# Expert layer 1 with the weights as the stationary operand, in a graph network and mixture-of-experts kernel

## The chip, the cores and the metric

The kernel runs on one core of one Trainium2 chip. The metric is the device time of one execution in microseconds (us), the median of several runs. Every profile below is one execution of the program, recorded by the hardware profiler. Short names of the engines: PE is TensorE (its weight loads are listed apart, as PEld), DVE is VectorE, ACT is ScalarE, POOL is GpSimd, SP is SyncE, which here only issues DMAs. A name with a q behind it (ACTq, SPq) is an instruction of that engine's queue that is not counted as busy time.

## What is computed

The input is a matrix x of 6250 nodes by 256 features and a list of 206,250 edges. First come a layer norm and two graph convolutions (each: a product with a 256x256 matrix, a sum over the edges, relu, batch norm). Then comes the part in which the change lies, a mixture of 16 experts in which every row takes its best two:

```
gate_logits = x @ gate_w + gate_b
topk_vals, topk_idx = jax.lax.top_k(gate_logits, K)          # K = 2 of E = 16
topk_w = jax.nn.softmax(topk_vals, axis=-1)
h = jax.nn.relu(jnp.einsum('bsh,ehf->bsef', x, w1) + b1)     # 256 -> 512
expert_out = jnp.einsum('bsef,efh->bseh', h, w2) + b2        # 512 -> 256
sel = jnp.take_along_axis(expert_out, topk_idx[:, :, :, None], axis=2)
moe = jnp.sum(topk_w[..., None] * sel, axis=2)
y = x + moe
```

The last step is a layer norm of y with a scale and a shift. All of it is in float32.

## The kernel before

The program runs its stages one after another, with a barrier of all engines between them: edges, input, counts and first sums, second convolution, gate, routing (`route_stage`), experts (`expert_stage`), and the final norm (`combine_stage`). The change lies in `expert_stage` alone.

The routing stage sorts the 12,500 pairs of a row and an expert by expert and cuts them into MT = 114 tiles of 128 slots. All slots of a tile have one expert, whose number stands in `m.expert`; `m.source` holds the row that each slot reads, `m.target` the row to which its result is added. All weights of layer 1 lie in SBUF as `m.ew1` (from the gate stage on), and those of layer 2 in four pieces `m.ew2[0..3]`, of which the last is loaded at the start of the expert stage (L1669).

For each tile the expert stage does the following. POOL gathers 128 rows with their weights into `xe` (L1678, two buffers). PE transposes them in two pieces (L1700), and ACT copies the result into `xeT` (L1741). PE multiplies layer 1 with `xeT` stationary and the expert's 512 columns moving (L1717), so that slots lie on partitions and hidden features in columns; ACT copies that to `hid` (L1754, one buffer); PE transposes `hid` in four pieces (L1707); DVE adds the bias of layer 1, which lies in columns, and applies the relu piece by piece into `hidT` (L1772, one buffer). PE multiplies layer 2 with `hidT` stationary (L1729). ACT has put the bias of layer 2 times the slot's weight into `ye` (L1749); it takes it from `bias_rows`, a copy of all 16 biases on all partitions that the ACT queue loads when the stage starts (L1735, 2 MB). DVE adds the product times the weight (L1765), and POOL adds the rows to the result in HBM (L1688). DVE also works out the weight of each slot from `xe` (L1779, `token_weight`).

The order on each engine is written out by hand, in a loop over t. In turn t, PE does the transposes of tile t, the four transposes of tile t-2, layer 1 of tile t-1 and layer 2 of tile t-2. ACT does the copy of tile t, the bias of tile t-2 and the copy of tile t-1. DVE does the sum of tile t-3, the relu of tile t-2 and the weight of tile t. POOL issues the gather of tile t+1 and the sum of tile t-3. The gather of a tile waits until the tile two before it has been read from `xe` by both of its readers, the transposes of PE and the weight of DVE:

```python
wait(pool, s_xt, t - XE + 1)     # XE = 2
wait(pool, s_ws, t - XE + 1)
```

A product of float32 operands appears on PE as two records of a weight load and two of a matmul, a transpose as one of each. Thus a tile has 2 + 4 transposes, 2 products of 512 columns (4 records, L1717) and 4 products of 256 columns (8 records, L1729).

Of the kernel before, what the change touches and what calls it, by code (L numbers as in the profile page):

```python
# [30 lines left out]
ACT = mybir.ActivationFunctionType  # L31
AX = mybir.AxisListType

P = 128
N = 6250
D = 256
# [20 lines left out]
NE = 16  # L57
FF = 512
GOOD, BAD = 0, 1
MT = -(-(2 * N + (P - 1) * NE) // P)  # L60
# [275 lines left out]
def wait(engine, sem, value):  # L336

    if not isinstance(value, int) or value > 0:
        engine.wait_ge(sem, value)  # L339
# [1302 lines left out]


def expert_stage(nc, m, ew2, eb2):
    XE, YE = 2, 3
    with ExitStack() as ctx:
        sem = m.sem

        def sb(name, shape, n, dt=F32):
            return [ctx.enter_context(nc.sbuf_tensor(f"{name}{i}", shape, dt)) for i in range(n)]  # L1650

        def ps(name):
            return [ctx.enter_context(nc.psum_tensor(f"{name}{i}", [P, 512], F32)) for i in range(2)]

        xe, xT, ye = sb("xe", [P, RW], XE), sb("xeT", [P, 2, P], 2), sb("ye", [P, D], YE)
        hid, hT = sb("hid", [P, FF], 1)[0], sb("hidT", [P, 4, P], 1)[0]
        wsel = sb("token_weight", [P, 1], 4)
        b2 = sb("bias2_rows", [P, NE, D], 1)[0]
        xps, hps, tps, yps = ps("xe_ps"), ps("hid_ps"), ps("hidT_ps"), ps("ye_ps")
        s_in, s_sum = [sem(f"xe_in{i}") for i in range(XE)], [sem(f"ye_summed{i}") for i in range(YE)]  # L1660
        s_xt, s_xc, s_h, s_hid, s_ht, s_hc, s_y, s_yb, s_yc, s_ws, s_w2, s_b2 = (sem(n) for n in (
            "xe_transposed", "xeT_copied", "hid_ready", "hid_copied", "hid_transposed", "hidT_copied", "ye_ready", "ye_bias_ready", "ye_copied",
            "token_weight_ready", "expert_weights2_in", "bias2_in"))

        with nc.Block() as block:
            @block.sync
            def _(sp):
                sp.wait_ge(s_in[1], 16)
                sp.dma_start(m.ew2[3][:], ew2[:, 3 * P:4 * P, :].rearrange("e p f -> p e f")).then_inc(s_w2, 16)  # L1669
                sp.wait_ge(s_w2, 16)  # L1670
                sp.wait_ge(m.s_weights2, 48)

# [20 lines left out]
            @block.tensor  # L1693
            def _(pe):
                for t in range(MT + 2):
                    if t < MT:
                        pe.wait_ge(s_in[t % XE], 16 * (t // XE + 1))
                        wait(pe, s_xc, t - 1)
                        for c in range(2):
                            last = pe.transpose(xps[t % 2][:, c * P:(c + 1) * P], xe[t % XE][:, c * P:(c + 1) * P], m.ident[:])  # L1700
                        last.then_inc(s_xt, 1)
                    if 0 <= t - 2 < MT:
                        a = t - 2
                        pe.wait_ge(s_hid, a + 1)
                        wait(pe, s_hc, a - 1)
                        for c in range(4):
                            last = pe.transpose(tps[a % 2][:, c * P:(c + 1) * P], hid[:, c * P:(c + 1) * P], m.ident[:])  # L1707
                        last.then_inc(s_ht, 1)
                    if 0 <= t - 1 < MT:
                        a = t - 1  # L1710
                        if a == 0:
                            pe.wait_ge(m.s_weights, 32)
                        e = pe.value_load(m.expert[0:1, a:a + 1], min_val=0, max_val=NE - 1)
                        pe.wait_ge(s_xc, a + 1)
                        wait(pe, s_hid, a - 1)
                        for k in range(2):
                            last = pe.matmul(hps[a % 2][:], xT[a % 2][:, k, :], m.ew1[:, k, bass.ds(e, 1), :].rearrange("p o f -> p (o f)"),  # L1717
                                             start=(k == 0), stop=(k == 1))
                        last.then_inc(s_h, 1)
                    if 0 <= t - 2 < MT:  # L1720
                        a = t - 2
                        if a == 0:
                            pe.wait_ge(m.s_weights2, 48)
                            pe.wait_ge(s_w2, 16)
                        e = pe.value_load(m.expert[0:1, a:a + 1], min_val=0, max_val=NE - 1)
                        pe.wait_ge(s_hc, a + 1)
                        wait(pe, s_yc, a - 1)
                        for k in range(4):
                            last = pe.matmul(yps[a % 2][:, 0:D], hT[:, k, :], m.ew2[k][:, bass.ds(e, 1), :].rearrange("p o f -> p (o f)"),  # L1729
                                             start=(k == 0), stop=(k == 3))  # L1730
                        last.then_inc(s_y, 1)

            @block.scalar
            def _(act):
                act.dma_start(b2[:].rearrange("p e n -> p (e n)"),  # L1735
                              eb2.rearrange("e n -> (e n)").rearrange("(a n) -> a n", a=1).to_broadcast([P, NE * D])).then_inc(s_b2, 16)
                for t in range(MT + 2):
                    if t < MT:
                        act.wait_ge(s_xt, t + 1)
                        wait(act, s_h, t - 1)  # L1740
                        act.activation(xT[t % 2][:].rearrange("p c n -> p (c n)"), xps[t % 2][:, 0:D], ACT.Copy).then_inc(s_xc, 1)  # L1741
                    if t >= 2:
                        a = t - 2
                        if a == 0:
                            act.wait_ge(s_b2, 16)
                        e = act.value_load(m.expert[0:1, a:a + 1], min_val=0, max_val=NE - 1)
                        act.wait_ge(s_ws, a + 1)
                        wait(act, s_sum[a % YE], 16 * (a // YE))
                        act.activation(ye[a % YE][:].unsqueeze(1), b2[:, bass.ds(e, 1), :], ACT.Copy, scale=wsel[a % 4][:]).then_inc(s_yb, 1)  # L1749
                    if 1 <= t <= MT:  # L1750
                        a = t - 1
                        act.wait_ge(s_h, a + 1)
                        wait(act, s_ht, a)
                        act.activation(hid[:], hps[a % 2][:], ACT.Copy).then_inc(s_hid, 1)  # L1754

            @block.vector
            def _(dve):
                for t in range(MT + 3):
                    if 0 <= t - 2 < MT:
                        e = dve.value_load(m.expert[0:1, t - 2:t - 1], min_val=0, max_val=NE - 1)  # L1760
                    if t >= 3:
                        a = t - 3
                        dve.wait_ge(s_y, a + 1)
                        dve.wait_ge(s_yb, a + 1)
                        dve.scalar_tensor_tensor(out=ye[a % YE][:], in0=yps[a % 2][:, 0:D], scalar=wsel[a % 4][:], in1=ye[a % YE][:],  # L1765
                                                 op0=ALU.mult, op1=ALU.add).then_inc(s_yc, 1)
                    if 0 <= t - 2 < MT:
                        a = t - 2
                        dve.wait_ge(s_ht, a + 1)
                        wait(dve, s_y, a)  # L1770
                        for c in range(4):
                            last = dve.tensor_scalar(hT[:, c, :], tps[a % 2][:, c * P:(c + 1) * P], m.b1t[:, bass.ds(e * 4 + c, 1)], 0.0,  # L1772
                                                     ALU.add, ALU.max)
                        last.then_inc(s_hc, 1)
                    if t < MT:
                        dve.wait_ge(s_in[t % XE], 16 * (t // XE + 1))
                        wait(dve, s_yc, t - 3)
                        wait(dve, s_yb, t - 3)
                        dve.scalar_tensor_tensor(out=wsel[t % 4][:], in0=xe[t % XE][:, D + 1:D + 2], scalar=m.second[:, t:t + 1],  # L1779
                                                 in1=xe[t % XE][:, D:D + 1], op0=ALU.mult, op1=ALU.add).then_inc(s_ws, 1)  # L1780
# [206 lines left out]
```

## Time and profile before

| | us |
|---|---|
| median of three runs | 2335.11 |
| lowest and highest of them | 2331.08, 2336.82 |
| span of the profiled execution | 2334.8 |
| of it, first to last layer 2 sum of the expert stage (L1765) | 1788.1 to 2251.1 |
| TensorE busy, share of the span | 86% |

The profiled execution's own time is its span, 2334.8 us, within 0.4 us of the median. The stages before the experts take 1766 us of it, and the final norm runs from about 2257 us to the end.

### The profile page before, as it was taken

The numbers are of one execution on the slowest core, as the hardware profiler recorded it, in microseconds if no ns is written. First come the engines' busy times: TensorE is split into PE (matmuls) and PEld (weight loads), VectorE is DVE, ScalarE is ACT, GpSimd is POOL, SyncE is SP. The second block draws the span as 40 slices with busy tenths as digits, with TensorE's granted clock in tenths as the row PEclk, the third lists the DMA queues.
The fourth block names the chain that finished last, engine by engine and source line by source line (L and its number), as shares of the span: only waits on it lengthen the run. The fifth ranks groups of instructions, "written<-read, shape, count | busy, mean of one in ns | idle before, by whom it ended". The sixth has DMA issues, their size and how long they took to land. (4 is left out here: it accounts for less than half of the span.)

```text
span 2334.8 us, 38181 instructions
## 1 busy us (share of the span) xinstructions
PE 2008.8 (86%) x11502; PEld 1553.6 (67%) x11502; DVE 1205.3 (52%) x2929; ACT 1076.2 (46%) x1754; POOL 479.4 (21%) x411
## 2 busy tenths in 40 slices
PE   1689999999999998799999999965527999999950
PEld 1467777777777776678888888854425666666630
DVE  6676777676777774622222222224473444444448
ACT  0357777777777775722223222214412333333324
POOL 5650000000000000000000000003323666666634
PEclk9989999999999999899999999987858999999985
DMA  3332111111111111422222222218583444444458
GB/s 97 82 126 85 64 62 64 55 59 62 64 64 50 64 62 67 128 94 88 85 80 80 80 80 83 86 50 293 166 204 106 65 64 66 66 66 64 65 112 254
DMA packets 135580, 213.39 MB, mean 91 GB/s; under 512 B 19551, under 2 KB 112093, under 8 KB 135349
## 3 DMA queue, kind: packets, MB, share of 16 engines
q1 hardware_dynamic: 105980, 160.25, 21.1%
q0 software_dynamic: 25056, 40.61, 9.9%
q10 hardware_dynamic: 4440, 11.31, 1.4%
q8 instruction: 46, 0.75, 0.1%
q14 instruction: 58, 0.47, 0.1%
HBM read 124.33 MB, written 94.22 MB: 94 GB/s over the span
## 5 line engine op out<-in xcount | busy, mean ns | idle before, releaser
L683 PE MATMUL sum_ps_b<-h,counts 128*128 128x512 f32 x2401 | 654.1, 408 | 0.0
L1166 PE MATMUL sum_ps_p<-h,wide 128*128 128x512 f32 x2401 | 559.2, 393 | 8.6 <-DVE wide L1100 8.6
L1166 PEld LDWEIGHTS sum_ps_p<-h,wide 128*128 128x128 f32 x2401 | 448.8, 189 | 100.9 <-DVE wide L1100 9.0
L683 PEld LDWEIGHTS sum_ps_b<-h,counts 128*128 128x128 f32 x2401 | 423.8, 189 | 71.9
L706 ACT ACTIVATE counts<-group_ps 128x784 fp32r<-128x784 f32 x392 | 323.9, 826 | 202.2 <-PE group_ps L674 202.1
L1248 POOL MEMSET gate_w_sb<- 128x256 f32 x1 | 0.3, 307 | 1405.2 <-POOLq L332 1405.2
L636 DVE TENSOR_TENSOR lo_onehot<-iota,loT 128x1024 bf16<-128x1024 f16 x392 | 267.5, 682 | 0.0
L674 PEld LDWEIGHTS group_ps<-key_onehot,lo_onehot 128*128 128x128 bf16 x3136 | 177.0, 116 | 101.0 <-issue 83.4
L674 PE MATMUL group_ps<-key_onehot,lo_onehot 128*128 128x98 bf16 x3136 | 227.6, 215 | 5.8 <-DVE lo_onehot L636 5.8
L1729 PEld LDWEIGHTS ye_ps<-ew,hidT 128*128 128x128 f32 x912 | 168.6, 190 | 78.5 <-issue 60.8
L630 DVE TENSOR_TENSOR key_onehot<-key_table,keyT 128x784 bf16<-128x784 f16 x392 | 218.0, 556 | 3.3 <-PE group_ps L674 2.3
L1717 PE MATMUL hid_ps<-ew,xeT 128*128 x456 | 218.1, 601 | 0.1
L1729 PE MATMUL ye_ps<-ew,hidT 128*128 x912 | 215.5, 379 | 1.4 <-DVE hidT L1772 1.4
L714 ACT ACTIVATE count_bytes<-counts 128x768 uint8<-128x768 f32 (+1 forms) x245 | 209.9, 858 | 0.0
L1688 POOL DMA_INDIRECT moe_sums<-ye,slot_target x114 | 182.0, 1596 | 132.7 <-DVE ye L1765 132.7
L540 DVE SCALAR_TENSOR_TENSOR z_p<-sum_ps_p,dis,low_p 128x256 f32<-128x256 f32 x49 | 23.7, 484 | 343.2 <-ACT low_p L534 343.2
L534 ACT ACTIVATE low_p<-sum_ps_p,dis 128x256 f32<-128x256 f32 x49 | 23.3, 475 | 341.4 <-PE sum_ps_p L1166 341.4
L1765 DVE SCALAR_TENSOR_TENSOR ye<-ye_ps,token_weight,ye 128x256 f32<-128x256 f32 x114 | 55.1, 483 | 239.2 <-PE ye_ps L1729 239.2
L1772 DVE TENSOR_SCALAR hidT<-hidT_ps,b_columns 128x128 f32<-128x128 f32 x456 | 128.4, 344 | 40.1 <-PE hidT_ps L1707 40.0
L1678 POOL DMA_INDIRECT xe<-token_rows,slot_source x114 | 112.5, 987 | 119.2 <-POOLq L332 60.3
L1741 ACT ACTIVATE xeT<-xe_ps 128x256 f32<-128x256 f32 x114 | 43.8, 384 | 166.6 <-PE xe_ps L1700 166.6
L1754 ACT ACTIVATE hid<-hid_ps 128x512 f32<-128x512 f32 x114 | 68.1, 597 | 113.3 <-PE hid_ps L1717 113.3
(244 smaller groups left out, 2063.1 us busy)
## 6 DMA issues: line engine op xcount, KB each, us to landing
counts<-count_bytes SPq DMA_DIRECT2D x49, 784.0 KB, 3.3
bytes_in<-counts SPq DMA_DIRECT2D x49, 784.0 KB, 4.4
y_parts<-moe_sums SPq DMA_DIRECT2D x48, 256.0 KB, 3.5
ew<-in_L_ffn_w ACTq DMA_DIRECT2D x2, 4096.0 KB, 30.2
ew<-in_L_ffn_w SPq DMA_DIRECT2D x4, 2048.0 KB, 17.6
moe_sums<-zero_row POOLq DMA_DIRECT2D x1, 6784.0 KB, 22.6
z_t<-zt_b SPq DMA_DIRECT2D x49, 128.0 KB, 1.7
zt_in<-z_t SPq DMA_DIRECT2D x49, 128.0 KB, 2.2
```

The lines of the kernel that those rows point to most:

```text
L630: dve.tensor_tensor(out[:], m.iota2[:].unsqueeze(1).to_broadcast([P, 4, KEYS, 2]), column.rearrange("p (g c) -> p g c", g=4).unsqueeze(2). ...
L636: dve.tensor_tensor(out[:], m.iota4[:].unsqueeze(1).to_broadcast([P, 2, P, 4]), column.rearrange("p (g c) -> p g c", g=2).unsqueeze(2).to_ ...
L674: last = pe.matmul(group_ps[q % RING][:, 4 * g + c, 0:KEYS], lo1[q % AHEAD][:, g, :, c], key1[q % AHEAD][:, 2 * g + c // 2, :, c % 2], sta ...
L683: last = pe.matmul(s.sum_ps[1 - r][:], counts[1 - r][:, h, :], m.h[:, h, :, :].rearrange("p a d -> p (a d)"), start=(h == 0), stop=(h == N ...
L706: act.activation(counts[r][:, :, q * 16:(q + 1) * 16].rearrange("p h (v d) -> p h v d", d=BD), group_ps[q % RING][:, :, 0:KEYS].rearrange( ...
L714: act.activation(bytes_[1 - r][:, first:end, :], counts[1 - r][:, first:end, :].bitcast(F32), ACT.Copy).then_inc(s_byte, 1)
L1166: last = pe.matmul(s.sum_ps[r][:], counts[r][:, h, :], m.h[:, h, :, :].rearrange("p a d -> p (a d)"), start=(h == 0), stop=(h == NT - 1))
L1678: pool.indirect_dma_start(out=xe[t % XE][:], out_offset=None, in_=m.rows, in_offset=bass.IndirectOffsetOnAxis(ap=m.source[:, t:t + 1], axi ...
L1688: pool.indirect_dma_start(out=m.acc, out_offset=bass.IndirectOffsetOnAxis(ap=m.target[:, a:a + 1], axis=0), in_=ye[a % YE][:], in_offset=N ...
L1717: last = pe.matmul(hps[a % 2][:], xT[a % 2][:, k, :], m.ew1[:, k, bass.ds(e, 1), :].rearrange("p o f -> p (o f)"), start=(k == 0), stop=(k ...
L1729: last = pe.matmul(yps[a % 2][:, 0:D], hT[:, k, :], m.ew2[k][:, bass.ds(e, 1), :].rearrange("p o f -> p (o f)"), start=(k == 0), stop=(k = ...
L1772: last = dve.tensor_scalar(hT[:, c, :], tps[a % 2][:, c * P:(c + 1) * P], m.b1t[:, bass.ds(e * 4 + c, 1)], 0.0, ALU.add, ALU.max)
```

## The change

In the expert stage, layer 1 is computed transposed. The weights of the tile's expert are the stationary operand, and `xeT` is the moving one, so that the product comes out with hidden features on partitions, as layer 2 wants it. For each of the four blocks of 128 hidden features there are two products of 128 columns. The copy to `hid` and the four transposes of it are gone, and DVE's relu reads the product itself. Since the expert's number is only known at run time, ACT copies the 256x512 weights of the tile into `tile_w1` (two buffers), from which PE takes them at fixed addresses; PE no longer reads the expert's number for layer 1. ACT's wait for the weights of layer 1 takes the place of PE's. `hidT` now has two buffers. The bias of layer 2 is loaded by the SP queue for each tile, from the row of its expert in HBM to all partitions (128 KB, three buffers), instead of once for all experts. DVE handles the relu of tile t-1 in turn t, where it handled tile t-2 before.

```diff
 def _(sp):
+    def load_bias(t):
+        e = sp.value_load(m.expert[0:1, t:t + 1], min_val=0, max_val=NE - 1)
+        wait(sp, s_yb, t - BE + 1)
+        sp.dma_start(b2[t % BE][:], eb2[bass.ds(e, 1), :].to_broadcast([P, D])).then_inc(s_b2[t % BE], 16)
+
+    load_bias(0)
     sp.wait_ge(s_in[1], 16)
     sp.dma_start(m.ew2[3][:], ew2[:, 3 * P:4 * P, :].rearrange("e p f -> p e f")).then_inc(s_w2, 16)
+    for t in range(1, MT):
+        load_bias(t)
...
 def _(pe):
-    if 0 <= t - 2 < MT:
-        a = t - 2
-        pe.wait_ge(s_hid, a + 1)
+    if 0 <= t - 1 < MT:
+        a = t - 1
+        pe.wait_ge(s_w1, a + 1)
+        pe.wait_ge(s_xc, a + 1)
         wait(pe, s_hc, a - 1)
         for c in range(4):
-            last = pe.transpose(tps[a % 2][:, c * P:(c + 1) * P], hid[:, c * P:(c + 1) * P], m.ident[:])
-        last.then_inc(s_ht, 1)
-    if 0 <= t - 1 < MT:
-        a = t - 1
...
-        for k in range(2):
-            last = pe.matmul(hps[a % 2][:], xT[a % 2][:, k, :], m.ew1[:, k, bass.ds(e, 1), :].rearrange("p o f -> p (o f)"),
-                             start=(k == 0), stop=(k == 1))
+            for k in range(2):
+                last = pe.matmul(hps[a % 2][:, c * P:(c + 1) * P], w1[a % 2][:, k, c * P:(c + 1) * P], xT[a % 2][:, k, :],
+                                 start=(k == 0), stop=(k == 1))
         last.then_inc(s_h, 1)
...
 def _(act):
-    act.dma_start(b2[:].rearrange("p e n -> p (e n)"),
-                  eb2.rearrange("e n -> (e n)").rearrange("(a n) -> a n", a=1).to_broadcast([P, NE * D])).then_inc(s_b2, 16)
+    act.wait_ge(m.s_weights, 32)
     for t in range(MT + 2):
         if t < MT:
+            e = act.value_load(m.expert[0:1, t:t + 1], min_val=0, max_val=NE - 1)
+            wait(act, s_h, t - 1)
+            act.activation(w1[t % 2][:].unsqueeze(2), m.ew1[:, :, bass.ds(e, 1), :], ACT.Copy).then_inc(s_w1, 1)
             act.wait_ge(s_xt, t + 1)
-            wait(act, s_h, t - 1)
             act.activation(xT[t % 2][:].rearrange("p c n -> p (c n)"), xps[t % 2][:, 0:D], ACT.Copy).then_inc(s_xc, 1)
...
-        if 1 <= t <= MT:
-            a = t - 1
-            act.wait_ge(s_h, a + 1)
-            wait(act, s_ht, a)
-            act.activation(hid[:], hps[a % 2][:], ACT.Copy).then_inc(s_hid, 1)
...
 def _(dve):
-    if 0 <= t - 2 < MT:
-        a = t - 2
-        dve.wait_ge(s_ht, a + 1)
-        wait(dve, s_y, a)
+    if 0 <= t - 1 < MT:
+        a = t - 1
+        dve.wait_ge(s_h, a + 1)
+        wait(dve, s_y, a - 1)
         for c in range(4):
-            last = dve.tensor_scalar(hT[:, c, :], tps[a % 2][:, c * P:(c + 1) * P], m.b1t[:, bass.ds(e * 4 + c, 1)], 0.0,
+            last = dve.tensor_scalar(hT[a % 2][:, c, :], hps[a % 2][:, c * P:(c + 1) * P], m.b1t[:, bass.ds(e * 4 + c, 1)], 0.0,
                                      ALU.add, ALU.max)
         last.then_inc(s_hc, 1)
```

One turn of PE's queue in the middle of the expert stage, before; L1713 and L1725 read the expert's number, `ISA` and `REGISTER_ALU` work out addresses, and `ew_0` to `ew_3` are the pieces of layer 2:

```order
L1700 MATMUL xe_ps<-ident,xe 128x128 x2
L1707 MATMUL hidT_ps<-ident,hid 128x128 x4
L1713 TENSOR_LOAD tile_expert
L1713 ISA x2
L1717 ISA
L1717 MATMUL hid_ps<-ew,xeT 128x512
L1717 ISA
L1717 MATMUL hid_ps<-ew,xeT 128x512
L1725 TENSOR_LOAD tile_expert
L1725 ISA x2
L1729 ISA
L1729 MATMUL ye_ps<-ew_0,hidT 128x256
```

The same turn of PE's queue after; the transposes of `xe` are now L1708, and `tile_w` is the copied weights:

```order
L1708 MATMUL xe_ps<-ident,xe 128x128 x2
L1717 MATMUL hidT_ps<-xeT,tile_w 128x128 x8
L1725 TENSOR_LOAD tile_expert
L1725 ISA x2
L1729 ISA
L1729 MATMUL ye_ps<-ew_0,hidT 128x256
```

Four transposes, two products of 512 columns and one reading of the expert's number have become eight products of 128 columns; layer 2 stands unchanged behind them.

One turn of ACT's queue at the same place, before:

```order
L1741 ACTIVATE xeT<-xe_ps 128x256
L1746 TENSOR_LOAD tile_expert
L1746 ISA x2
L1749 ISA
L1749 ACTIVATE ye<-bias_rows,token_weight 128x256
L1754 ACTIVATE hid<-hid_ps 128x512
```

And after:

```order
L1738 TENSOR_LOAD tile_expert
L1738 ISA x2
L1740 ISA
L1740 ACTIVATE tile_w<-ew 128x1024
L1742 ACTIVATE xeT<-xe_ps 128x256
L1748 ACTIVATE ye<-tile_bias,token_weight 128x256
```

A copy of 512 columns from PSUM at the end of the turn has become a copy of 1024 columns at its head, and the reading of the expert's number has moved from the bias to that copy. POOL's queue keeps its order.

## Rows read from the trace of the kernel before

**Rows 1.** Stage windows, expert stage: us and instructions of each engine, granted clock, DMA share, GB/s
```profile
1788.10:2251.60 463.50, 461.49 (x2026) 320.16 (x2024) 196.24 (x677) 166.88 (x336) 288.05 (x222) 1.00 0.42 64
```
**Rows 2.** Timeline, one steady turn: start us, us, engine, line, tiles, count [idle before]
```profile
1902.75 0.38 PE L1700 MATMUL xe_ps<-ident,xe 128*128 128x128 f32 x2
...
1902.96 0.48 DVE L1765 SCALAR_TENSOR_TENSOR ye<-ye_ps,token_weight,ye 128x256 f32<-128x256 f32 x1 [2.08 <-PE ye_ps L1729]
1902.97 0.60 PE L1707 MATMUL hidT_ps<-ident,hid 128*128 128x128 f32 x4
...
1903.41 1.88 PE L1717 MATMUL hid_ps<-ew,xeT 128*128 x4
1903.72 1.60 POOL L1688 DMA_INDIRECT moe_sums<-ye,slot_target  x1 [1.11 <-DVE ye L1765]
1903.72 1.13 DVE L1772 TENSOR_SCALAR hidT<-hidT_ps,b_columns 128x128 f32<-128x128 f32 x4 [0.28 <-PE hidT_ps L1707]
...
1904.77 0.21 DVE L1779 SCALAR_TENSOR_TENSOR token_weight<-xe,slot_is_second 128x1 f32<-128x1 f32 x1
...
1905.13 1.89 PE L1729 MATMUL ye_ps<-ew,hidT 128*128 x8
1905.33 0.60 ACT L1754 ACTIVATE hid<-hid_ps 128x512 f32<-128x512 f32 x1 [0.95 <-PE hid_ps L1717]
1905.73 0.99 POOL L1678 DMA_INDIRECT xe<-token_rows,slot_source  x1 [0.41 <-issue]
...
1906.86 0.38 PE L1700 MATMUL xe_ps<-ident,xe 128*128 128x128 f32 x2
```
**Rows 3.** Timeline, gate stage: products of 128 columns, 128x128 weights
```profile
1643.12 1.06 PE L1320 MATMUL gate_ps<-gate_w_sb,xnT 128*128 128x128 f32 x8
...
1644.02 0.60 PE L1330 MATMUL xn_t_ps<-ident,xn 128*128 128x128 f32 x4
```
**Rows 4.** One line's instructions: L1320, duration in ns min/median/max
```profile
L1320 PEld LDWEIGHTS gate_ps<-gate_w_sb,xnT x196: 186/192/338, 1587.0 to 1686.9; 128*128 128x128 f32 x196
```
**Rows 5.** One line's instructions: the gathers L1678, issue to landing
```profile
DMA to landing us min/median/max: 2.7/2.9/6.8
```
**Rows 6.** Timeline, start of the expert stage
```profile
1766.53 0.35 ACTq L1735 DMA_DIRECT2D bias_rows<-in_L_ffn_b  x1
1767.25 1.08 POOL L1678 DMA_INDIRECT xe<-token_rows,slot_source  x1 [60.29 <-POOLq L332]
1768.63 0.95 POOL L1678 DMA_INDIRECT xe<-token_rows,slot_source  x1 [0.30 <-issue]
1774.21 0.51 DVE L1779 SCALAR_TENSOR_TENSOR token_weight<-xe,slot_is_second 128x1 f32<-128x1 f32 x2 [8.71 <-DMA xe<-token_rows,slot_source]
...
1774.49 0.38 SPq L1669 DMA_DIRECT2D ew<-in_L_ffn_w  x1
...
1775.48 3.78 PE L1717 MATMUL hid_ps<-ew,xeT 128*128 x4
...
1784.28 0.21 DVE L1779 SCALAR_TENSOR_TENSOR token_weight<-xe,slot_is_second 128x1 f32<-128x1 f32 x1
...
1785.24 0.95 POOL L1678 DMA_INDIRECT xe<-token_rows,slot_source  x1 [7.86 <-DVE token_weight L1779]
...
1786.20 1.89 PE L1729 MATMUL ye_ps<-ew,hidT 128*128 x8
```
**Rows 7.** One line's instructions: the load L1669, issue to landing
```profile
DMA to landing us min/median/max: 9.1/9.1/9.1
```
**Rows 8.** DMA issues: out<-in, count, KB each, median us to landing
```profile
gamma_sb<-in_L_ffn_gamma SPq DMA_DIRECT2D x1, 128.0 KB, 4.7
```
**Rows 9.** Timeline, the last layer 2 sum but one
```profile
2247.21 0.48 DVE L1765 SCALAR_TENSOR_TENSOR ye<-ye_ps,token_weight,ye 128x256 f32<-128x256 f32 x1 [2.21 <-PE ye_ps L1729]
```
**Rows 10.** One line's instructions: L1765, its first and last start
```profile
L1765 DVE SCALAR_TENSOR_TENSOR ye<-ye_ps,token_weight,ye x114: 482/483/485, 1788.1 to 2251.1; 128x256 f32<-128x256 f32 x114
```
**Rows 11.** One line's instructions: ACT's scaled copies of the routing stage
```profile
L1603 ACT ACTIVATE rest<-one,row_plus x7: 1055/1057/1057, 1736.6 to 1759.5; 128x912 bf16<-128x912 bf16 x7
```

More of the change, by code:

```diff
@@ L1644, in expert_stage @@
 def expert_stage(nc, m, ew2, eb2):
-    XE, YE = 2, 3
+    XE, YE, BE = 2, 3, 3
     with ExitStack() as ctx:
@@ L1655, in expert_stage @@
         xe, xT, ye = sb("xe", [P, RW], XE), sb("xeT", [P, 2, P], 2), sb("ye", [P, D], YE)
-        hid, hT = sb("hid", [P, FF], 1)[0], sb("hidT", [P, 4, P], 1)[0]
+        hT, w1 = sb("hidT", [P, 4, P], 2), sb("tile_w1", [P, 2, FF], 2)
         wsel = sb("token_weight", [P, 1], 4)
[L1658 to L1663, printed above, removed]
+        b2 = sb("tile_bias2", [P, D], BE)
+        xps, hps, yps = ps("xe_ps"), ps("hidT_ps"), ps("ye_ps")
+        s_in, s_sum, s_b2 = ([sem(f"{name}{i}") for i in range(n)] for name, n in (("xe_in", XE), ("ye_summed", YE), ("tile_bias2_in", BE)))
+        s_xt, s_xc, s_h, s_hc, s_y, s_yb, s_yc, s_ws, s_w1, s_w2 = (sem(n) for n in (
+            "xe_transposed", "xeT_copied", "hidT_ready", "hidT_copied", "ye_ready", "ye_bias_ready", "ye_copied",
+            "token_weight_ready", "tile_w1_copied", "expert_weights2_in"))
         with nc.Block() as block:
@@ L1701, in _ @@
                         last.then_inc(s_xt, 1)
-                    if 0 <= t - 2 < MT:
-                        a = t - 2
-                        pe.wait_ge(s_hid, a + 1)
+                    if 0 <= t - 1 < MT:
+                        a = t - 1
+                        pe.wait_ge(s_w1, a + 1)
+                        pe.wait_ge(s_xc, a + 1)
                         wait(pe, s_hc, a - 1)
                         for c in range(4):
-                            last = pe.transpose(tps[a % 2][:, c * P:(c + 1) * P], hid[:, c * P:(c + 1) * P], m.ident[:])
-                        last.then_inc(s_ht, 1)
-                    if 0 <= t - 1 < MT:
-                        a = t - 1
[L1711 to L1715, printed above, removed]
-                        for k in range(2):
-                            last = pe.matmul(hps[a % 2][:], xT[a % 2][:, k, :], m.ew1[:, k, bass.ds(e, 1), :].rearrange("p o f -> p (o f)"),
-                                             start=(k == 0), stop=(k == 1))
+                            for k in range(2):
+                                last = pe.matmul(hps[a % 2][:, c * P:(c + 1) * P], w1[a % 2][:, k, c * P:(c + 1) * P], xT[a % 2][:, k, :],
+                                                 start=(k == 0), stop=(k == 1))
                         last.then_inc(s_h, 1)
@@ L1728, in _ @@
                         for k in range(4):
-                            last = pe.matmul(yps[a % 2][:, 0:D], hT[:, k, :], m.ew2[k][:, bass.ds(e, 1), :].rearrange("p o f -> p (o f)"),
+                            last = pe.matmul(yps[a % 2][:, 0:D], hT[a % 2][:, k, :], m.ew2[k][:, bass.ds(e, 1), :].rearrange("p o f -> p (o f)"),
                                              start=(k == 0), stop=(k == 3))
@@ L1743, in _ @@
                         a = t - 2
-                        if a == 0:
-                            act.wait_ge(s_b2, 16)
-                        e = act.value_load(m.expert[0:1, a:a + 1], min_val=0, max_val=NE - 1)
+                        act.wait_ge(s_b2[a % BE], 16 * (a // BE + 1))
                         act.wait_ge(s_ws, a + 1)
                         wait(act, s_sum[a % YE], 16 * (a // YE))
-                        act.activation(ye[a % YE][:].unsqueeze(1), b2[:, bass.ds(e, 1), :], ACT.Copy, scale=wsel[a % 4][:]).then_inc(s_yb, 1)
-                    if 1 <= t <= MT:
-                        a = t - 1
-                        act.wait_ge(s_h, a + 1)
-                        wait(act, s_ht, a)
-                        act.activation(hid[:], hps[a % 2][:], ACT.Copy).then_inc(s_hid, 1)
+                        act.activation(ye[a % YE][:], b2[a % BE][:], ACT.Copy, scale=wsel[a % 4][:]).then_inc(s_yb, 1)
             @block.vector
@@ L1758, in _ @@
                 for t in range(MT + 3):
-                    if 0 <= t - 2 < MT:
-                        e = dve.value_load(m.expert[0:1, t - 2:t - 1], min_val=0, max_val=NE - 1)
+                    if 0 <= t - 1 < MT:
+                        e = dve.value_load(m.expert[0:1, t - 1:t], min_val=0, max_val=NE - 1)
                     if t >= 3:
@@ L1766, in _ @@
                                                  op0=ALU.mult, op1=ALU.add).then_inc(s_yc, 1)
-                    if 0 <= t - 2 < MT:
-                        a = t - 2
-                        dve.wait_ge(s_ht, a + 1)
-                        wait(dve, s_y, a)
+                    if 0 <= t - 1 < MT:
+                        a = t - 1
+                        dve.wait_ge(s_h, a + 1)
+                        wait(dve, s_y, a - 1)
                         for c in range(4):
-                            last = dve.tensor_scalar(hT[:, c, :], tps[a % 2][:, c * P:(c + 1) * P], m.b1t[:, bass.ds(e * 4 + c, 1)], 0.0,
+                            last = dve.tensor_scalar(hT[a % 2][:, c, :], hps[a % 2][:, c * P:(c + 1) * P], m.b1t[:, bass.ds(e * 4 + c, 1)], 0.0,
                                                      ALU.add, ALU.max)
```

## The prediction

> **What bounds the kernel now.** I read the stage windows first. In the expert stage PE is busy for 461.5 of 463.5 us at a granted clock of 1.00 (2.4 GHz), while DVE has 196 us, ACT 167 us, POOL 288 us, and the DMA engines are busy 0.42 of the time [rows 1]. "Busy" could hide gaps, so I read one steady turn in order of time. The transposes of `xe` start at 1902.75 and again at 1906.86, a turn of 4.11 us; over the 111 turns that are alike I use 4.10, by the first and the last sum (below). The starts inside the turn are 0.22, 0.44 and 1.72 us apart, and 1.73 us from layer 2 to the next turn [rows 2]. So a tile costs 0.22 (two transposes) + 0.44 (four transposes, 0.11 each) + 1.72 (layer 1) + 1.73 (layer 2) = 4.11 us, with no hole. Everything else fits beside it, but not by much everywhere: the gather that starts at 1905.73 fetches the tile whose transposes begin at 1902.75 + 8.2 = 1910.95. It lands 2.9 us after its start [rows 5], at 1908.6, so 2.3 us early.
>
> **What PE gains per tile.** The four transposes go: −0.44 us. Layer 1's four records of 512 columns (1.72 us, or 0.43 each) become sixteen of 128 columns. The columns are the same in number: four records of 512 or sixteen of 128 are 2048 either way, and by columns alone that is 16 × 0.43/4 = 1.72 us. But each record now needs a weight load of its own of 128x128, four times as many as before. The trace has exactly this form, in the gate product: float32, 128x128 weights, 128 columns, each weight used once. Eight such records start at 1643.12 and the next group starts at 1644.02, which is 0.1125 us for each [rows 3], although each of their loads is recorded at 0.19 us [rows 4]. So loads overlap each other and the matmuls, and I take 16 × 0.1125 = 1.80 us, +0.08 against now. Bounds: 1.72 us (columns alone) and 16 × 0.19 = 3.04 us (each load after the other); I stay at the row of the same form. The turn becomes 4.10 − 0.44 + 0.08 = 3.74; the gate's spacing includes the step to the next group, so I take **3.73 us**. Reading one expert number fewer frees only PE's queue.
>
> **The ends of the stage.** First and last sum of the stage are at 1788.1 and 2251.1 [rows 10], 113 intervals in 463.0 us; the last but one sum is at 2247.21, so the last interval is 3.9 us [rows 9]. The one before it lacks the transposes of `xe`: 4.10 − 0.21 = 3.89. That leaves 455.2 us for 111, or 4.10 each. After: 111 × 3.73 = 414.0, then 3.52, then only layer 2, 1.75, since the relu of the last tile (1.13 us, starting 0.15 behind the product) is done while layer 2 of the tile before runs (1.73). Sum 419.3 instead of 463.0: **−43.7 us**.
>
> **The start of the stage.** The 2 MB of `bias_rows` are issued at 1766.53, ahead of the first gather at 1767.25, and that gather is seen to land only at 1774.21, 7.0 us later instead of 2.9 [rows 5, 6]. Without those 2 MB it should land at about 1770.2 and the second, started at 1768.63, at 1771.5. The load of the last piece of layer 2 waits for the second gather: issued at 1771.8 instead of 1774.49, landed 9.1 us later [rows 7] at 1780.9. PE is at the lower of its two levels (1.2 GHz) there: four records of layer 1 take 3.78 us against 1.88 [rows 2, 6]. At that level each of its two first products of layer 1 takes some 3.6 us, from 1771.6 to about 1779, so layer 2 of tile 0 waits for its weights and starts at about 1781.0, where it now starts at 1786.20: −5.2 us. If the clock is still low then, up to 1.7 us come back. I take **−4 us**, bounds −2 and −6. After 1788 the stages behind are the same.
>
> **What is added elsewhere.** ACT gets a copy of 1024 columns. The nearest rows are 912 bf16 columns in 1.06 us and 512 columns in 0.60 us [rows 2, 11]; scaled by columns that is 1.19 to 1.20 us, with a bound below of 1.06. ACT's busy time per tile is 166.9/113 = 1.48 us; less 0.60 and plus 1.2 it is 2.1 of 3.73 us. The copy waits for layer 1 two tiles back, starts about 1.5 us before PE's turn and is needed more than one turn later, so it lies in cover. If the cover were gone, at most 1.2 us per tile would be added. The bias loads: the nearest row is the 128 KB load of gamma to all partitions, 4.7 us [rows 8]. It is issued when the bias three tiles earlier has been used and is needed almost three turns later, about 10 us: covered. SP's queue holds nothing else but the end of the stage. In the DMA engines, 262 KB per turn now take 0.42 × 4.10 = 1.72 us; at the same rate 128 KB more take at most 0.86 us, and 2.58 of 3.73 us is a share of 0.69. The relu and its buffers: DVE has 1.74 us per tile of 3.73.
>
> **The wait that comes next.** The change moves the relu of a tile behind layer 1, from early in the turn to its middle, and on DVE the weight of tile t is queued behind it; the gather of tile t+2 waits for that weight. Counted from the start of the transposes of `xe`: layer 1 starts at 0.22, its last record starts 15 × 0.1125 later and ends 0.27 after that, at 2.18; relu from 2.33, weight from 3.38 to 3.59 (1.05 behind the relu's start, as now [rows 2]). The start of POOL after DVE is 0.28 us in one row (1903.44 to 1903.72, [rows 2]) and 0.75 us in the only gather that waited for a weight (1784.49 to 1785.24, [rows 6]); so the gather starts at 3.87 to 4.34 and lands at 6.77 to 7.24 with 2.9 us. It is needed at 2 × 3.73 = 7.46. The margin shrinks from 2.3 us to 0.2 to 0.7 us, and PE still sets the pace. POOL's own instructions, 0.99 + 1.60 and two gaps of 0.3 to 0.4, make 3.4 us, also below.
>
> **Sum.** 2334.8 − 43.7 − 4 = 2287.1 us for the profiled execution; the median stood 0.3 us above it, so 2287.4; given the thin margin of the gather I round up to **2288 us**. Its own range: the turn from 3.66 (no added cost per record) to 3.77, and the start from −6 to −2, gives 2278 to 2294.
>
> **Rival 1: the gather sets the turn.** The loop from one tile to the second after it is 3.87 to 4.34 plus the landing time, for two turns. If the landing grows over 3.1 to 3.6 us, because the bias packets now share the DMA engines, PE waits for `xe`. For it: a gather beside a bulk load took 6.8 us [rows 5]; against it: the share of 0.69 is an upper bound, and the bias load is issued near 2 us of the turn, when the gather's own packets are still 3 us off. With landings such that the turn is 3.78 to 4.0 us, the time is 5 to 30 us above the sum: 2293 to 2318, middle about 2300. PE would have gaps ahead of L1708.
>
> **Rival 2, slower: the weight loads are not hidden.** If sixteen loads per tile run one after another at 0.19 us, layer 1 takes 3.04 us, the turn is 4.97 us, and 111 × 0.87 = 97 us more, less 5 for the ends, gives 2427 us. It decides from a spacing of (4.10 − 0.22 − 1.73)/16 = 0.134 us per record on; against it stands 0.1125 in the gate stage [rows 3]. For it: there a group has only eight, between transposes.
>
> The Trainium skill, page "TensorE: Matmul & The Clock Gate", section "Back-to-back issue gap", says that in a stream of load and matmul pairs the spacing is set by both, and gives about 81 ns at 128 columns where the columns alone give 56. An estimate by that page's ratio, 1.45 times the column time, is 0.155 us per record here, a turn of 4.4 us and a kernel some 30 us slower than before, about 2365. By that rule, the trace does not agree: its pairs of 128 columns are spaced 0.1125 us at 0.107 of column time.
>
> **Rival 3, slower: the gather loop passes 4.1 us.** The same loop as in rival 1, with landings beyond 8.2 − 4.34 = 3.9 us or more: at 4.5 us the turn is 4.4, and the kernel takes about 2360 us.
>
> **Chances.** The sum 0.64; rival 1 0.24; rival 2 with anything between 0.134 and 0.19 0.07; rival 3 0.02; the gain partly eaten by something unseen, near no change, 0.03. About 0.3% (7 us) is what a measurement of this kernel can tell from no change. Faster: 0.64 + 0.24 + 0.02 = 0.90. Slower: 0.08. Same: 0.02. For 8 in 10 I take the sum's own range and most of rival 1: 2278 to 2308.
>
> **What would show it.** Right: the sixteen records of L1717 in 1.8 us, turns of 3.73 us, PE without waits between them, the first gather landing 3 us after its start, layer 2 of tile 0 near 1781. A "PE waits for DMA xe" at L1708 in each turn means rival 1; records of L1717 more than 0.12 us apart mean rival 2. A wait at L1717 for `tile_w` would show that ACT's copy was costed wrongly.

## The result, and the profile after

| | us |
|---|---|
| before, median of 4 runs (lowest to highest) | 2335.97 (2331.08 to 2339.07) |
| after, median of 4 runs (lowest to highest) | 2322.64 (2321.22 to 2326.19) |
| ratio after / before, 95% interval | 0.9947 (0.9935 to 0.9959) |
| span of the profiled execution after | 2324.2 |
| first to last layer 2 sum, before and after | 463.0 and 457.2 |

The kernel is 0.5% faster, 13 us. The forecast was 2288 us, with a range from 2278 to 2308: the sign was right, and more than two thirds of the gain are missing. They are missing in one place, the turn of the expert stage.

The stage windows of the kernel after, answering to [rows 1]: us of PE, PEld, DVE, ACT and POOL busy with their instructions, then the granted clock, the DMA engines' share and GB/s.

```profile
1788.00:2240.00 452.00, 426.69 (x2877) 380.66 (x2876) 192.74 (x666) 201.98 (x329) 284.75 (x220) 1.00 0.55 97
```

PE is now busy for 94% of the stage, not for all of it, and the clock is still 1.00. The waits of the same stage (who waited for whom, us in total, times, longest) name the reason:

```profile
PEld xe_ps L1708 <- DMA xe<-token_rows,slot_source: 48.2, 59, 1.9
...
PE xe_ps L1708 <- DMA xe<-token_rows,slot_source: 24.7, 52, 1.5
```

In about every second tile PE waits for the gathered rows. Two turns in order of time, answering to [rows 2]:

```profile
1900.94 0.44 PE L1708 MATMUL xe_ps<-ident,xe 128*128 128x128 f32 x2 [0.19 <-DMA xe<-token_rows,slot_source]
...
1901.18 0.98 POOL L1686 DMA_INDIRECT xe<-token_rows,slot_source  x1 [0.84 <-DVE token_weight L1773]
1901.22 1.95 PE L1717 MATMUL hidT_ps<-xeT,tile_w 128*128 128x128 f32 x16
...
1903.01 1.89 PE L1729 MATMUL ye_ps<-ew,hidT 128*128 x8
1903.30 1.06 ACT L1740 ACTIVATE tile_w<-ew 128x1024 f32 x1 [1.10 <-PE hidT_ps L1717]
1903.32 1.13 DVE L1766 TENSOR_SCALAR hidT<-hidT_ps,b_columns 128x128 f32<-128x128 f32 x4 [2.05 <-PE hidT_ps L1717]
1904.36 0.21 DVE L1773 SCALAR_TENSOR_TENSOR token_weight<-xe,slot_is_second 128x1 f32<-128x1 f32 x1
...
1904.73 0.38 PE L1708 MATMUL xe_ps<-ident,xe 128*128 128x128 f32 x2
...
1905.33 0.98 POOL L1686 DMA_INDIRECT xe<-token_rows,slot_source  x1 [1.26 <-PE xe_ps L1708]
1905.43 0.50 ACT L1748 ACTIVATE ye<-tile_bias,token_weight 128x256 f32<-128x256 f32 x1
...
1908.98 0.44 PE L1708 MATMUL xe_ps<-ident,xe 128*128 128x128 f32 x2 [0.35 <-DMA xe<-token_rows,slot_source]
```

Read it as a loop: two turns lie between the gather of a tile and the gather of the second tile after it, which uses the same buffer. The rows of a tile are there at 1900.94. Its weight is made at 1904.36 to 1904.57, since DVE has it behind the relu, and the relu behind layer 1. The gather of the second tile after it starts 0.76 us later, at 1905.33, and PE has its rows at 1908.98. That is 8.04 us for two turns. The turn in which PE does not wait takes 1904.73 − 1900.94 = 3.79 us with a little wait at its head, and 3.73 or 3.74 without any; the other takes 4.25. Over the stage the intervals of the layer 2 sums alternate like that, 3.73 and then 4.0 to 5.5, with a mean of 4.07 where 3.73 was forecast.

The landings of the gathers over the whole kernel, answering to [rows 5]:

```profile
DMA to landing us min/median/max: 2.7/3.5/6.9
```

The start of the stage, answering to [rows 6]:

```profile
1764.51 1.08 POOL L1686 DMA_INDIRECT xe<-token_rows,slot_source  x1 [58.83 <-POOLq L332]
...
1768.30 1.31 PE L1708 MATMUL xe_ps<-ident,xe 128*128 128x128 f32 x4 [8.43 <-DMA xe<-token_rows,slot_source]
1768.90 0.38 SPq L1675 DMA_DIRECT2D ew<-in_L_ffn_w  x1
...
1769.27 0.94 POOL L1686 DMA_INDIRECT xe<-token_rows,slot_source  x1 [2.42 <-PE xe_ps L1708]
...
1776.23 0.69 PE L1708 MATMUL xe_ps<-ident,xe 128*128 128x128 f32 x2 [2.92 <-DMA xe<-token_rows,slot_source]
...
1780.12 2.46 PE L1729 MATMUL ye_ps<-ew,hidT 128*128 x8
```

The first gather lands 3.8 us after its start instead of 7.0. From that start to layer 2 of tile 0 it is 15.6 us, before 18.95, and to the first sum 18.1 instead of 20.9. The gather of tile 2, issued at 1769.27 beside the load of the last piece of layer 2, lands 6.9 us later, and PE waits for it until 1776.23. The stages ahead of the experts, which did not change, ended 2.7 us earlier in this execution.

### The profile page after: what moved, and what is told of

It is laid out like the page before. It is cut to its first block and busy times, and to the rows that moved or that the text cites. A ratio compares the mean times of both kernels' runs of the same rounds, so it can differ in the third digit from the quotient of the medians.

```text
span 2324.2 us, 39785 instructions
## 1 busy us (share of the span) xinstructions
PE 1977.6 (85%) x12414; PEld 1621.8 (70%) x12414; DVE 1207.0 (52%) x2929; ACT 1116.2 (48%) x1754; POOL 479.1 (21%) x411
## 5 line engine op out<-in xcount | busy, mean ns | idle before, releaser
L1717 PE MATMUL hidT_ps<-xeT,tile_w 128*128 128x128 f32 x1824 | 225.8, 278 | 0.0
L1717 PEld LDWEIGHTS hidT_ps<-xeT,tile_w 128*128 128x128 f32 x1824 | 216.0, 194 | 0.4 <-issue 0.3
L1740 ACT ACTIVATE tile_w<-ew 128x1024 f32 x114 | 120.5, 1057 | 132.7 <-PE hidT_ps L1717 125.8
L1102 ACT ACTIVATE wide<-bytes_in 128x2432 fp32r<-128x2432 uint8 x49 | 109.3, 2232 | 5.7 <-DMA bytes_in<-counts 5.7
```

What stands on the lines that cost most here:

```text
L1717: last = pe.matmul(hps[a % 2][:, c * P:(c + 1) * P], w1[a % 2][:, k, c * P:(c + 1) * P], xT[a % 2][:, k, :], start=(k == 0), stop=(k == 1))
L1740: act.activation(w1[t % 2][:].unsqueeze(2), m.ew1[:, :, bass.ds(e, 1), :], ACT.Copy).then_inc(s_w1, 1)
```

## The experiments

The kernel before was measured again beside each group of experiments, with medians of 2334.97 to 2335.87 us, so medians of different experiments can be compared to about 1 us. A mean turn is that of the 111 turns that are alike: the time from first to last layer 2 sum, less the last two intervals (3.51 and 1.73 us in the kernel after), over 111.

**Theory A**: the gather's turn-around sets the turn (rival 1 of the prediction), its landing having grown from 2.9 to 3.5 us because of the bias loads. **Theory B**: the landing grew for another reason, such as POOL's next sum right behind the gather. **Theory C**: something other than the gather holds the turn.

**No bias loads after the first three** (it leaves out part of the computation: only three tiles get a bias of their own).

```diff
-for t in range(1, MT):
+for t in range(1, BE):
     load_bias(t)
...
-act.wait_ge(s_b2[a % BE], 16 * (a // BE + 1))
+if a < BE:
+    act.wait_ge(s_b2[a % BE], 16)
```

> The kernel after, but the bias of layer 2 is loaded only for the first three tiles, and each later tile takes the buffer as it stands, without a wait (part of the computation is left out: all but three tiles get a wrong bias). Theory A (the gather loop sets the turn, and its landing grew from 2.9 to 3.5 us because the bias packets share the DMA engines): landing back near 2.9 us, loop 3.6 + 0.8 + 2.9 = 7.3 us for two turns, below 7.46, so turns of 3.73 us without waits for xe, about 38 us less than the kernel after (2285). Theory B (landing grew because POOL starts the next sum right behind the gather, or because the gather follows the sum otherwise than before): landing stays 3.5 and the time stays within 8 us of the kernel after.

Measured: 2309.13 us, ratio to the kernel before 0.9892 (0.9876 to 0.9909); the mean turn is 3.92 us. The landings of the gathers:

```profile
DMA to landing us min/median/max: 2.7/2.8/6.9
```

Theory B falls: without bias packets the median landing is back at 2.8 us, with POOL's order unchanged. But A forecast 2285 us and 24 us of that did not come. Most turns are 3.73 us now, and every fourth or fifth is still 4.0 to 5.1. One of those, with the gather that starts at 1897.74 and its landing, and the packets of DMA in the last 4 us before PE goes on (queue: packets, MB, share):

```profile
1901.92 0.44 PE L1708 MATMUL xe_ps<-ident,xe 128*128 128x128 f32 x2 [0.87 <-DMA xe<-token_rows,slot_source]
```

```profile
DMA to landing us min/median/max: 4.1/4.1/4.1
```

```profile
q0 software_dynamic: 227, 0.30, 47.1%
q8 instruction: 1, 0.02, 1.9%
```

One packet of q8, the queue that the profile calls instruction, of 16 KB, lies in that stretch. Of the 107 turns from 1790 to 2225 us, 26 have such a packet in their last 4 us, and 23 of these are over 3.85 us; of the other 81, 6 are. So the long landings go together with packets of that queue. No run took these packets away, so this is an association and not a shown cause.

**Three buffers for `xe`.** The gather then waits for the tile three before it.

```diff
-XE, YE, BE = 2, 3, 3
+XE, YE, BE = 3, 3, 3
```

> The kernel after with three xe buffers instead of two. Gather loop (A and B alike): the loop now spans three turns, (3.6 + 0.8 + 3.6) / 3 = 2.7 us, so PE is the bound again: turns of 3.73 us, last to first layer 2 sum 419 to 422 us, about 36 us less than the kernel after (2286), PE without waits at L1708. Theory C (something other than the gather's turn-around holds the turn, for example POOL's own instructions or the ACT copy): turns stay near 4.07 us and the time within 8 us of the kernel after.

Measured: 2289.29 us, ratio 0.9804 (0.9788 to 0.9820). Turns of 3.73 or 3.74 us, mean 3.737, and from 1788 us on only one turn is longer than 3.8 us, 4.00. Theory C falls: POOL, DVE and ACT can all keep 3.73 us, and the loop through the two buffers was what held the turn.

**The weight ahead of the relu on DVE**, two buffers as in the kernel after.

```diff
 def _(dve):
...
+    if t < MT:
+        dve.wait_ge(s_in[t % XE], 16 * (t // XE + 1))
...
+        dve.scalar_tensor_tensor(out=wsel[t % 4][:], in0=xe[t % XE][:, D + 1:D + 2], scalar=m.second[:, t:t + 1],
     if 0 <= t - 1 < MT:
         a = t - 1
         dve.wait_ge(s_h, a + 1)
...
-    if t < MT:
-        dve.wait_ge(s_in[t % XE], 16 * (t // XE + 1))
...
-        dve.scalar_tensor_tensor(out=wsel[t % 4][:], in0=xe[t % XE][:, D + 1:D + 2], scalar=m.second[:, t:t + 1],
```

> The kernel after with DVE's token weight ahead of the relu in each turn, as it stood before the change in effect. Gather loop: the weight is ready about 0.7 us after xe is there instead of 3.6 us, so the gather starts near 1.8 us of the turn or when POOL is free, and lands more than 1 us early even with 3.6 us of landing: turns of 3.73 us, about 36 us less than the kernel after. Rival: POOL then has the gather and the sum in another order of release, and its own 3.4 us per turn or the landing hold the turn near 3.9 to 4.0: 10 to 20 us less only.

Measured: 2288.72 us, ratio 0.9799 (0.9782 to 0.9815), mean turn 3.737 us. The landings (first line below) are nearly as long as in the kernel after, 3.3 against 3.5 us in the median, and the gathers start early enough for this not to matter (the gather at 1902.33 starts ahead of the transposes at 1903.42, not behind them):

```profile
DMA to landing us min/median/max: 2.8/3.3/7.1
```

```profile
1902.33 0.99 POOL L1686 DMA_INDIRECT xe<-token_rows,slot_source  x1 [0.30 <-issue]
...
1903.42 0.20 PEld L1708 LDWEIGHTS xe_ps<-ident,xe 128*128 128x128 f32 x2 [0.46 <-DMA xe<-token_rows,slot_source]
...
1903.69 1.95 PE L1717 MATMUL hidT_ps<-xeT,tile_w 128*128 128x128 f32 x16
1903.81 0.21 DVE L1765 SCALAR_TENSOR_TENSOR token_weight<-xe,slot_is_second 128x1 f32<-128x1 f32 x1
```

First to last sum, the whole of the stage's turns:

```profile
L1759 DVE SCALAR_TENSOR_TENSOR ye<-ye_ps,token_weight,ye x114: 482/484/486, 1783.9 to 2203.9; 128x256 f32<-128x256 f32 x114
```

420.0 us. The order of two instructions on an engine that is idle for half of the time was worth 34 us.

**The bias load alone**, on the kernel before.

```diff
+load_bias(0)
...
+for t in range(1, MT):
+    load_bias(t)
...
-act.dma_start(b2[:].rearrange("p e n -> p (e n)"),
-              eb2.rearrange("e n -> (e n)").rearrange("(a n) -> a n", a=1).to_broadcast([P, NE * D])).then_inc(s_b2, 16)
...
-act.activation(ye[a % YE][:].unsqueeze(1), b2[:, bass.ds(e, 1), :], ACT.Copy, scale=wsel[a % 4][:]).then_inc(s_yb, 1)
+act.activation(ye[a % YE][:], b2[a % BE][:], ACT.Copy, scale=wsel[a % 4][:]).then_inc(s_yb, 1)
```

> The kernel before with the bias of layer 2 loaded per tile by the SP queue, and nothing else changed. Theory A: the gather's landing grows from 2.9 to about 3.5 us here too, which its margin of 2.3 us hides: turn stays 4.10 us; the first gather lands 3 to 4 us after its start instead of 7, the stage starts 2 to 4 us sooner: 2331 to 2334 us. Theory B: landing stays at 2.9 us. If the bias load itself cost time on the path, the kernel would be slower than before.

Measured: 2331.71 us, ratio 0.9984 (0.9975 to 0.9994), 4 us less. The landing grows here too, from 2.9 to 3.2 us, and the margin hides it; the turn stays 4.10 us. From the first gather to the first sum it is 19.0 us instead of 20.9.

```profile
DMA to landing us min/median/max: 3.0/3.2/6.7
```

**One wait instead of two ahead of the gather.** The weight of a tile comes behind its transposes in any case, so the first wait says nothing new after the first tiles.

```diff
-wait(pool, s_xt, t - XE + 1)
+if t - XE + 1 == 1:
+    wait(pool, s_xt, 1)
 wait(pool, s_ws, t - XE + 1)
```

> The kernel after, but the gathers behind the first three wait only for DVE's token weight, which comes behind the transposes of xe anyway (the relu ahead of it on DVE waits for layer 1, which stands behind them on PE). Theory A (the 0.76 us from the weight to the gather's start is the price of a second wait): start 0.3 us behind the weight, loop 0.45 us shorter for two turns, mean turn from 4.07 to about 3.87 us, 20 to 25 us less than the kernel after (about 2300). Rival: the 0.76 us is the gather's own start after any wait: turn and time as in the kernel after.

Measured: 2294.08 us, ratio 0.9824 (0.9809 to 0.9839), mean turn 3.78 us. The weight and the gather that waited for it:

```profile
1902.16 0.21 DVE L1774 SCALAR_TENSOR_TENSOR token_weight<-xe,slot_is_second 128x1 f32<-128x1 f32 x1
...
1902.63 0.98 POOL L1687 DMA_INDIRECT xe<-token_rows,slot_source  x1 [0.84 <-DVE token_weight L1774]
```

From 1902.37 to 1902.63, 0.26 us instead of 0.76, and so for all 80 gathers from 1850 to 2150 us: with the second wait the gather starts 0.5 us later. The gain is larger than the expected 0.2 us per turn, 0.29, and the landings say why:

```profile
DMA to landing us min/median/max: 2.7/2.8/7.2
```

They are short although each tile loads its bias. In the kernel after, the bias load is issued some 1.4 us behind the transposes of `xe` (1906.11, with them at 1904.73). The gather starts 0.1 to 0.2 us behind the transposes when PE has waited for its rows, but 0.6 behind them when it has not. In the first case the bias load comes 1.1 us or more behind the gather's start, in the second 0.8 us. Of 74 gathers between 1850 and 2150 us, the 35 with the bias load 0.5 to 1.0 us behind them landed after 3.6 us in the median, none below 3.3; the 39 others after 2.8. In this run all 80 gathers have it over 1 us behind, and their median is 2.8. The packets of the two in the kernel after, for a gather that lands in 2.8 us (1903.2 to 1903.7, the last of its packets) and for one that lands in 3.6 (1908.0 to 1908.5):

```profile
q0 software_dynamic: 33, 0.07, 36.2%
q1 hardware_dynamic: 23, 0.02, 28.2%
...
q1 hardware_dynamic: 58, 0.05, 45.6%
q0 software_dynamic: 6, 0.00, 2.5%
```

In the second case the bias packets (q1) take the engines while the last of the gather's (q0) are only just coming. This gave **theory D**: what counts is how far behind the gather the bias load is issued, not the traffic as such.

**Each bias loaded twice.**

```diff
-sp.dma_start(b2[t % BE][:], eb2[bass.ds(e, 1), :].to_broadcast([P, D])).then_inc(s_b2[t % BE], 16)
+sp.dma_start(b2[t % BE][:, 0, :], eb2[bass.ds(e, 1), :].to_broadcast([P, D])).then_inc(s_b2[t % BE], 16)
+sp.dma_start(b2[t % BE][:, 1, :], eb2[bass.ds(e, 1), :].to_broadcast([P, D])).then_inc(s_b2[t % BE], 16)
...
-act.wait_ge(s_b2[a % BE], 16 * (a // BE + 1))
+act.wait_ge(s_b2[a % BE], 32 * (a // BE + 1))
```

> The kernel after with each tile's bias loaded twice, the second time into a buffer that nothing reads. Taking the per-tile load away took 0.17 us off the mean turn. Theory A (the packets of the bias load lengthen the gather's landing): landing median from 3.5 to 3.8 to 4.2 us, mean turn 4.2 to 4.4 us, 15 to 35 us more than the kernel after, so 2338 to 2358, level with or slower than the kernel before. Rival (only the first bias load meets the gather, the second lies in idle time of the DMA engines): within 6 us of the kernel after.

Measured: 2367.20 us, ratio 1.0131 (1.0115 to 1.0146), landing median 4.0 us, mean turn 4.44: slower than the kernel before, and by more than expected. It is the loop of rival 3, at the landing of 4 us from which the prediction had it begin.

**Three buffers and the weight ahead.** Both edits above.

> The kernel after with three xe buffers and the token weight ahead of the relu. Each alone gave turns of 3.73 us, which is TensorE's own work, so both together give the same: 2286 to 2291 us. If the few waits left at the start of the stage (18 to 24 us in total with either one) come from the gather as well, up to 3 us less.

Measured: 2290.35 us, ratio 0.9803 (0.9790 to 0.9816), five runs. Nothing is added: each alone removes the whole wait, and the last 3 us at the start did not come. (The control, a third buffer in the kernel before, gave no result: beside `bias_rows` it does not fit, SBUF is 68 bytes per partition short.)

**The bias load held until a gather has landed**, a first test of theory D.

```diff
 wait(sp, s_yb, t - BE + 1)
+if 2 <= t < MT - 1:
+    sp.wait_ge(s_in[(t + 1) % XE], 16 * ((t + 1) // XE + 1))
```

> The kernel after with the same bias load for every tile, but issued only when the gather of the next tile has landed, so that no bias packets can lie ahead of a gather's. In the kernel after, gathers whose bias load was issued 0.75 us behind them landed after 3.5 to 4.0 us, and those with 1.2 us or more mostly after 2.8. Theory D (it is the order of the two transfers that counts, not the traffic): landing median 2.8, mean turn as without the bias loads, 3.90 us, about 2305 to 2311 us. Rival (the DMA engines' load as such lengthens landings): landing median stays near 3.5 and the time within 6 us of the kernel after (2323). The bias could also come too late for ACT, which would show as ACT waiting for tile_bias.

Measured: 2330.54 us, ratio 0.9982 (0.9972 to 0.9992), in the median 8 us slower than the kernel after, landing median 3.5. The profiled execution, the fastest of ten, has a mean turn of 4.06 us, as in the kernel after, so its trace does not show where the 8 us lie. The edit missed its aim: the landing for which it waits comes about when the next gather starts, and the bias load was issued from 0.7 us ahead of that start to 0.3 us behind it in most turns. It says only that this place is no better than 0.8 us behind.

**The bias load held until layer 1 of the turn is done.**

```diff
 wait(sp, s_yb, t - BE + 1)
+wait(sp, s_h, t - 1)
```

> The kernel after with the same bias load for every tile, but held until layer 1 of the turn is done (2.2 us of the turn), so that it is issued 1.6 us behind the gather's start in every turn, not 0.75 us in every second. (Held until the landing of a gather, it was issued 0.3 us ahead of the next gather's start, and landings stayed at 3.5 us.) Theory D (a bias load issued less than about 1 us behind the gather's start gets its packets ahead of the gather's or among them): landing median 2.8 us, mean turn near 3.90 as without any bias load, about 2305 to 2312 us. Rival (the traffic as such lengthens landings): median near 3.5 and the time within 6 us of the kernel after (2323).

Measured: 2314.77 us, ratio 0.9918 (0.9897 to 0.9939), mean turn 3.98. The bias load is now issued 1.8 us or more behind each gather's start, and

```profile
DMA to landing us min/median/max: 2.6/2.9/6.9
```

the median landing is that of the kernel before, with all bias traffic in place. So the place of the bias load counts, as theory D has it, for the median. In time it brings 8 of the 14 us that leaving out the bias brought; the rest sits in single landings of 3.6 to 4.6 us, 19 of the 76 between 1850 and 2150 us. A packet of q8 lies between start and landing in 17 of these 19 and in 2 of the 57 others: the association again, whose cause no run settles.

As stated, theory D is too simple. In the run with the bias load alone, the next load comes 2.4 us or more behind the gather's start, and still the landings between 1850 and 2150 us are 3.0 us at the shortest and 3.2 in the median, where the kernel before, without these loads, has 2.7 and 2.8. With three buffers and with the weight ahead the next load comes 2.1 us or more behind, and the median is 3.3. What these have in common is a load ahead of the gather, by 1.2 to 1.7 us, as in these two lines of the bias load alone:

```profile
1902.02 0.34 SPq L1672 DMA_DIRECT2D tile_bias<-in_L_ffn_b  x1
...
1903.62 0.99 POOL L1687 DMA_INDIRECT xe<-token_rows,slot_source  x1 [0.41 <-issue]
```

Where the median landing was 2.8 or 2.9 us with all loads in place, the load before lay further ahead: 2.65 us or more for the 39 gathers of the kernel after, 2.2 us or more with one wait, 1.9 us for nearly all in the last run. So the traces speak for both neighbours of a gather counting. No run moved one of them alone, and this stays an association.

## Why the prediction was wrong

*What bounds the kernel now*: right. PE's own work was the turn, and a turn without waits costs what the sum of its pieces says.

*What PE gains per tile*: right. The sixteen records of layer 1 take 1.95 us to the end of the last, (1.95 − 0.275)/15 = 0.112 us apart, as in the gate stage [rows 3]. Rival 2 is out: the weight loads, recorded at 0.19 us each, are hidden under products of 128 columns. With it goes the estimate of 2365 us by the ratio of the Trainium skill, page "TensorE: Matmul & The Clock Gate", section "Back-to-back issue gap". The turn of 3.73 us is seen with three buffers and with the weight ahead, and 420.0 us from first to last sum against 419.3 worked out. The forecast of 2288 us is what the kernel does (2288.7 and 2289.3) once the gather is out of the way.

*The start of the stage*: −2.8 to the first sum, −3.3 to layer 2 of tile 0, −4 forecast. The size is near, and in part by luck, since the wait was another one. The prediction had layer 2 of tile 0 wait for its weights until 1781. They landed 9.8 us after 1768.90, at 1778.7, and were not waited for. What the sum left out is the gather of tile 2, whose transposes stand ahead of layer 1 of tile 1 and of layer 2 of tile 0 in PE's queue: it landed 6.9 us after its start, and PE waited 2.9 us for it. The first landing took 3.8 us, not 2.9, and layer 2 of tile 0 ran partly at the lower clock (granted clock 0.72 from 1780.1 to 1782.2 us; 2.46 us instead of 1.89), the loss that the prediction had named.

*What is added elsewhere*: the copy of the weights takes 1.06 us, the lower bound, not 1.2. The bias load itself is in time (3.3 us to landing). "The relu and its buffers" and POOL's 3.4 us per turn held, by the experiment with three buffers.

*The wait that comes next*: **this step failed.** It concluded that the gather lands 0.2 to 0.7 us early and that PE still sets the pace; instead PE waited for `xe` in every second turn. It had the loop, its parts and its order right: weight ready at 3.59 us (measured 3.63), start of POOL 0.28 to 0.75 us behind it (0.76), against 7.46 us of room. The term that was mis-sized is the landing: 2.9 us, taken from a kernel in which the program has nothing else on the DMA engines there beside gathers and sums. It is 3.5 us in the median and 3.6 where the bias load is close behind, and 4.5 or more in single cases. With 3.6, or 3.65 until PE starts, the loop is 3.63 + 0.76 + 3.65 = 8.04, the two turns measured above. The landings of the steady stage in the kernel before, from 1850 to 2150 us, went up to 3.8 us already:

```profile
DMA to landing us min/median/max: 2.7/2.8/3.8
```

There 2.3 us of margin hid them; 0.2 us does not. The busy share of the DMA engines, from which the prediction argued, was 0.55, below its bound of 0.69, and said nothing of this.

Rival 1 named that cause and gave the reason against it that was wrong: "the bias load is issued near 2 us of the turn, when the gather's own packets are still 3 us off". That is the load of the turn in which the weight is made. The load that meets the gather is the next turn's. In a periodic schedule the instruction that collides can be that of the neighbouring turn. The rival's threshold, a landing over 3.1 to 3.6 us, was right, and so was its warning sign, PE waiting for `xe` at L1708; its chance of 0.24 was too low for a margin of 0.2 to 0.7 us, and its price of 2293 to 2318 us ended 5 us short of the result, since it went up to a mean turn of 4.0 us, where 4.07 came.

By size, in mean turns: 4.07 in the kernel after, 3.98 with the bias load moved away from the gather, 3.92 without bias loads, 3.78 with one wait, 3.737 with a third buffer or the weight ahead. These are single edits, not steps of one sum; they overlap, as the last two show.

## What to carry to other kernels

When a change shortens the engine that sets the pace, write down every loop with its fixed number of buffers and compare it with the new turn, with the longest landing of the trace in it, not the median. A buffer is free when its last reader is done: look which small instruction that is and what it is queued behind; here a token weight of 0.2 us behind the relu cost 34 us. And a transfer that is "covered" can still cost, by lengthening the landing of one that is not.

## What had not been expected of the hardware

A second semaphore wait on the gather of POOL puts its start 0.5 us later (0.76 against 0.26 us behind the instruction that releases it). A 128 KB load on the SP queue that is issued 0.8 us behind the start of that gather goes with a landing of 3.6 us instead of 2.8 in the median. With the load 1.1 us or more behind and the one before 1.9 us or more ahead the median is 2.8 to 2.9; with one 1.5 to 1.6 us ahead it is 3.2 to 3.3. Landings over 4 us come together with 16 KB packets of the instruction queue: 5 of 6 between 1850 and 2150 us in the kernel after, 5 of 5 without bias loads, 11 of 11 in the last run.
